# Two aggregation passes with per-block sums in PSUM and one tile in 64 fetched by SyncE

### Which function is being tuned?

```python
def _sage_layer(h, edge_src, edge_dst, W, b, inv_deg):
    msgs = h[edge_src]
    agg = jax.ops.segment_sum(msgs, edge_dst, num_segments=h.shape[0]) * inv_deg
    y = jnp.concatenate([h, agg], axis=1)
    return y @ W + b
...
h = _sage_layer(x, edge_src, edge_dst, W1, b1, inv_deg)
h = jax.nn.relu(h)
h = _sage_layer(h, edge_src, edge_dst, W2, b2, inv_deg)
```

### What was edited?

Each block's sums now accumulate in one of four PSUM banks, by matmuls without start or stop; VectorE only copies a finished block to SBUF and clears its bank. The selection matrices are built by ScalarE, with four `Abs` and one `Relu` for each group of four steps. SyncE announces landed tiles and gives places back, eight groups behind. Of every lap of 64 tiles the last one is left out of GpSimd's gathers (24 tiles in a pass): SyncE reads its 128 row numbers into registers, 16 at a time, and issues one DMA for each row, 8 rows in each of the 16 groups, into one of two places (the ring has 65). Setup writes two further tables, the bank of each step and the last step group of each block. The diff, cut:

```diff
                                  ti[P - 1:P, SJ - 1:SJ]).then_inc(steps_out, 16)
                     sp.dma_start(t.b_d.rearrange("(j a) b -> (a b) j", a=P // CH), bi[:, :],
                                  allow_slow_non_contiguous=True).then_inc(steps_out, 16)
-                    for table, rows_i in ((t.slot_d, slot), (t.need_d, need), (t.last_d, lastuse)):
+                    for table, rows_i in ((t.slot_d, slot), (t.need_d, need), (t.last_d, lastuse), (t.bank_d, bank)):
                         sp.dma_start(table.rearrange("(j p) -> p j", p=P), rows_i[:, :],
                                      allow_slow_non_contiguous=True).then_inc(steps_out, 16)
-                    sp.wait_ge(steps_out, 112)
+                    sp.wait_ge(steps_out, 128)
                     sp.dma_start(tpi[:, :], t.t_d[0:STEPS].rearrange("(j p) -> p j", p=P),
                                  allow_slow_non_contiguous=True).then_inc(near_in, 16)
...
+                    sp.wait_ge(ends_ready, 1)
+                    sp.dma_start(t.end_d.rearrange("(p a) -> p a", a=1), endg[0:NB, :],
+                                 allow_slow_non_contiguous=True).then_inc(tables_out, 16)
                     sp.wait_ge(recs_ready, 1)
...
-                dve.tensor_scalar(slot[:, :], tci[:, :], RING - 1, None, ALU.bitwise_and)
+                link(dve.tensor_scalar(slot[:, :], tci[:, :], RING - 1, None, ALU.bitwise_and))
+                link(dve.tensor_copy(bi[:, :], bf[:, :]))
+                link(dve.tensor_scalar(odd[:, :], tci[:, :], RING.bit_length() - 1, None, ALU.arith_shift_right))
+                link(dve.tensor_scalar(odd[:, :], odd[:, :], 1, None, ALU.bitwise_and))
+                link(dve.tensor_scalar(lap_tile[:, :], slot[:, :], LAP_TILE, None, ALU.is_ge))
+                link(dve.tensor_tensor(odd[:, :], odd[:, :], lap_tile[:, :], ALU.mult))
+                link(dve.tensor_tensor(slot[:, :], slot[:, :], odd[:, :], ALU.add))
+                dve.tensor_scalar(bank[:, :], bi[:, :], SUM_BANKS - 1, None, ALU.bitwise_and)
                 dve.tensor_scalar(need[:, :], tci[:, :], GR.bit_length() - 1, None, ALU.arith_shift_right)
                 link(dve.tensor_copy(fini[:, :], fin[:, :]))
                 link(dve.tensor_scalar(lastuse[:, :], fini[:, :], GR.bit_length() - 1, None, ALU.arith_shift_right))
-                link(dve.tensor_scalar(b128[:, :], bf[:, :], float(P), None, ALU.mult))
-                dve.tensor_copy(bi[:, :], bf[:, :]).then_inc(steps_ready, 1)
+                dve.tensor_scalar(b128[:, :], bf[:, :], float(P), None, ALU.mult).then_inc(steps_ready, 1)
+                link(dve.tensor_tensor(below[:, :], fbc[:, :], tile[:, :], ALU.subtract))
+                link(dve.tensor_scalar(tile[:, :], below[:, :], part[:, 0:1], 0.0, ALU.is_le, ALU.add, accum_out=upto[:, :]))
+                link(dve.tensor_tensor(ended[:, :], upto[:, :], part[:, :], ALU.add))
+                link(dve.tensor_scalar(ended[:, :], ended[:, :], STEPS - 1.0, None, ALU.min))
+                link(dve.tensor_copy(endi[:, :], ended[:, :]))
+                dve.tensor_scalar(endg[:, :], endi[:, :], GR.bit_length() - 1, None, ALU.arith_shift_right).then_inc(ends_ready, 1)
...
-                def release(n):
-                    last = sp.value_load(lastuse[0:1, bass.ds(n, 1)], min_val=0, max_val=STEPS // GR - 1)
-                    sp.wait_ge(sums_ready, last + 1)
-                    sp.sem_inc(place_free, 1)
+                rows = [sp.alloc_register(f"{tag}_row{i}") for i in range(2 * PART)]
+
+                def load_mine(b, lap):
+                    sp.dma_start(mine[:, b, :], src_rows.rearrange("(a n) -> a n", a=1)[:, bass.ds((lap * RING + LAP_TILE) * P, P)]
+                                 ).then_inc(mine_in[b], 16)
+
+                def fetch(b, part):
+                    if part % 2 == 0:
+                        sp.load(rows, mine[0:1, b, part * PART:(part + 2) * PART])
+                    for i in range(PART):
+                        r = part * PART + i
+                        row = sp.snap(rows[part % 2 * PART + i], min_val=0, max_val=NP - 1)
+                        place = (LAP_TILE + b) * MW
+                        sp.dma_start(msg[r:r + 1, place:place + D], table[bass.ds(row, 1), :]).then_inc(rows_in[b], 16)
+
+                def landed(k, half):
+                    gathers = GR if k < RG - 1 else GR - 1
+                    sp.wait_ge(gathered[k], 16 * gathers * half + 16 * gathers)
+                    sp.sem_inc(tiles_in, 1)
+
+                def half_lap(half, b, g, first, last_lap):
+                    if not last_lap:
+                        load_mine(1 - b, half + 1)
+                    for k in range(RG):
+                        if k == RG - 1:
+                            sp.wait_ge(rows_in[b], 16 * P * g + 16 * P)
+                        landed(k, half)
+                        if k >= BEHIND or not first:
+                            last = sp.value_load(lastuse[0:1, bass.ds(half * RG + (k - BEHIND), 1)],
+                                                 min_val=0, max_val=STEPS // GR - 1)
+                            sp.wait_ge(sums_ready, last + 1)
+                            sp.sem_inc(place_free, 1)
+                        if k < BEHIND:
+                            fetch(b, BEHIND + k)
+                        elif not last_lap:
+                            if k == BEHIND:
+                                sp.wait_ge(mine_in[1 - b], 16 * (g + b) + 16)
+                                sp.sem_inc(go_s, 1)
+                            fetch(1 - b, k - BEHIND)
 
...
-                with sp.Fori(0, LAPS - 1) as g:
+                load_mine(0, 0)
+                sp.wait_ge(mine_in[0], 16)
+                for part in range(BEHIND):
+                    fetch(0, part)
+                half_lap(0, 0, 0, True, False)
+                load_src(0, 2)
+                half_lap(1, 1, 0, False, False)
+                load_src(1, 3)
+                with sp.Fori(1, LAPS - 1) as g:
                     for b in range(2):
-                        for k in range(RG):
-                            release(g * (2 * RG) + (b * RG + k))
+                        half_lap(g * 2 + b, b, g, False, False)
                         load_src(b, g * 2 + (b + 2))
-                for k in range(RG):
-                    release((LAPS - 1) * 2 * RG + k)
+                half_lap(2 * LAPS - 2, 0, LAPS - 1, False, False)
                 load_src(0, 2 * LAPS)
+                half_lap(2 * LAPS - 1, 1, LAPS - 1, False, True)
                 for k in range(REST):
-                    release((2 * LAPS - 1) * RG + k)
+                    landed(k, 2 * LAPS)
...
-                    for i in range(GR):
+                    for i in range(GR if k < RG - 1 else GR - 1):
                         j = k * GR + i
                         pool.indirect_dma_start(
                             msg[:, j * MW:j * MW + D], None, table,
...
-                def lap(g):
+                def release(c, k):
+                    top = act.value_load(newest[0:1, bass.ds(c * KG + k, 1)], min_val=0, max_val=NB - 1)
+                    if k % (EARLY // GR) == 0:
+                        tiles = act.value_load(need[0:1, bass.ds(c * (CH // EARLY) + k * GR // EARLY, 1)],
+                                               min_val=0, max_val=GROUPS - 1)
+                        act.wait_ge(tiles_in, tiles + 1)
+                    act.wait_ge(bank_free, top + 1)
+                    act.wait_ge(sel_built, KG * c + k + 1)
+                    act.sem_inc(sel_ready, 1)
+
+                def build(c, h, k, used):
+                    if used is not None:
+                        act.wait_ge(sums_ready, KG * used + k + 1)
+                    lo = h * CH + k * GR
+                    for i in range(GR):
+                        act.activation(sel[:, lo + i, :], t.iota[:, :], ACT.Abs,
+                                       bias=rel[:, bass.ds(c * CH + (k * GR + i), 1)], scale=-1.0).then_inc(away_ready, 1)
+                    act.wait_ge(away_ready, CH * c + (GR * k + GR))
+                    act.activation(sel[:, lo:lo + GR, :], sel[:, lo:lo + GR, :], ACT.Relu, bias=1.0,
+                                   scale=-1.0).then_inc(sel_built, 1)
+
+                def chunk(n, h, used):
+                    for k in range(KG):
+                        release(n, k)
+                        build(n + 1, 1 - h, k, used)
+
+                def pair(g):
                     for h in range(2):
-                        own.scalar(act, (g * 2 + h, h, g))
-                        for k in range(h * (RG // 2), (h + 1) * (RG // 2)):
-                            act.wait_ge(gathered[k], 16 * GR * g + 16 * GR)
-                            act.sem_inc(tiles_in, 1)
-
-                lap(0)
+                        n = g * 2 + h
+                        own.scalar(act, (n, h, g))
+                        chunk(n, h, n - 1 if not (isinstance(n, int) and n == 0) else None)
+
```

(168 more changed lines are left out.)

### What does the profiler show before the change?

One profiled execution on the slowest core, in us unless ns is written; L12 is line 12 of the kernel. 1 busy time (PEld: TensorE's weight loads), 2 busy tenths in 40 slices (PEclk: granted clock), 3 DMA queues, 4 the chain that ended last, 5 costly groups with the idle time before them and its releaser, 6 DMA issues. The chain is left out here.

```text
span 9303.0 us, 136379 instructions
## 1 busy us (share of the span) xinstructions
PE 4981.6 (54%) x23720; PEld 4235.1 (46%) x23721; DVE 5226.4 (56%) x14857; ACT 3069.6 (33%) x6894; POOL 6343.5 (68%) x6767
## 2 busy tenths in 40 slices
PE   1444434446444444345566666666646666666664
PEld 0333333335444433333455555555425555555552
DVE  5333333334433333336577777777757777777776
ACT  2000000002000000003466666666416666666653
POOL 4777777772777777776577777777217777777761
PEclk8666556657556666667677767777776777777777
DMA  6222222225222222224555555555255555555543
GB/s 124 63 63 63 63 62 62 63 61 170 63 63 61 63 63 63 61 63 122 156 165 161 165 160 165 161 165 161 81 174 163 161 166 161 165 161 165 161 136 111
DMA packets 626359, 1087.90 MB, mean 117 GB/s; under 512 B 211481, under 2 KB 394810, under 8 KB 625870
## 3 DMA queue, kind: packets, MB, share of 16 engines
q0 software_dynamic: 261920, 645.88, 25.0%
q1 hardware_dynamic: 257678, 361.65, 12.6%
q10 hardware_dynamic: 106400, 77.09, 2.8%
HBM read 980.84 MB, written 103.25 MB: 117 GB/s over the span
## 5 line engine op out<-in xcount | busy, mean ns | idle before, releaser
L1494 POOL DMA_INDIRECT conv_kv<-key_value,conv_src x3328 | 3184.5, 957 | 1404.0 <-issue 973.9
L727 POOL DMA_INDIRECT second_msg<-sage_hidden_projected,second_src x1564 | 1491.1, 953 | 625.4 <-issue 473.6
L727 POOL DMA_INDIRECT first_msg<-sage_in,first_src x1564 | 1487.8, 951 | 535.4 <-issue 465.6
L1715 PE MATMUL conv_ps_sums<-conv_kv,conv_sel 128*128 128x136 f32 x6656 | 1302.9, 349 | 542.6 <-DVE sums L1643 501.4
L1701 PE MATMUL conv_ps_query<-query_table,conv_selT 128*128 x6656 | 1358.8, 368 | 268.3 <-issue 150.4
L1715 PEld LDWEIGHTS conv_ps_sums<-conv_kv,conv_sel 128*128 128x128 f32 x6656 | 1135.8, 246 | 676.1 <-DVE sums L1643 658.8
L1701 PEld LDWEIGHTS conv_ps_query<-query_table,conv_selT 128*128 128x128 f32 x6656 | 1195.0, 266 | 356.9 <-issue 342.4
L1643 DVE TENSOR_TENSOR sums<-sums,conv_ps_sums 128x136 f32 x3328 | 972.6, 292 | 462.5 <-PE conv_ps_sums L1715 138.1
L821 PE MATMUL first_ps_sums<-first_msg,first_sel 128*128 x3328 | 727.5, 399 | 669.8 <-ACTq L747 508.5
L1780 ACT ACTIVATE conv_sel<-iota_row,conv_rel 128x128 f32<-128x128 f32 x3328 | 1051.8, 386 | 55.0 <-PE conv_ps_sums L1715 54.3
L821 PE MATMUL second_ps_sums<-second_msg,second_sel 128*128 x3328 | 721.2, 397 | 623.6 <-ACTq L747 452.6
(11 more groups left out here) (238 smaller groups left out, 5069.8 us busy)
## 6 DMA issues: line engine op xcount, KB each, us to landing
conv_place<-place_rows SPq DMA_DIRECT2D x416, 512.0 KB
conv_kv<-key_value,conv_src POOLq DMA_INDIRECT x3328, 2.9
first_msg<-sage_in,first_src POOLq DMA_INDIRECT x1564, 2.5
second_msg<-sage_hidden_projected,second_src POOLq DMA_INDIRECT x1564, 2.5
conv_pen<-run_penalties SPq DMA_DIRECT2D x416, 48.5 KB
sage_own_hidden<-first_own_out ACTq DMA_DIRECT2D x49, 256.0 KB
sage_dense_own<-sage_own_hidden SPq DMA_DIRECT2D x14, 896.0 KB
sage_hidden_transposed<-sage_dense_hid SPq DMA_DIRECT2D x14, 896.0 KB
```

The source lines that it names most:

```text
L727: pool.indirect_dma_start(msg[:, j * MW:j * MW + D], None, table, bass.IndirectOffsetOnAxis(ap=src[:, b, j:j + 1], axis=0)).then_inc(gathe ...
L1494: pool.indirect_dma_start(kv[:, h * CH + j, :], None, t.kv_d, bass.IndirectOffsetOnAxis(ap=src[:, h, j:j + 1], axis=0)).then_inc(gathered[ ...
L1715: last = pe.matmul(sums_of(h, step), sel[:, k % SELG, step % GR, :], kv[:, h * CH + step, DEN:2 * D], start=True, stop=True)
```

### What were the times without the change?

| what | us |
|---|---|
| median of 3 runs (lowest to highest) | 9308.93 (9305.02 to 9310.25) |
| profiled execution's own time | 9304.79 |
| its span | 9303.0 |
| busy in the span: GpSimd, VectorE, TensorE, ScalarE | 6343.5, 5226.4, 4981.6, 3069.6 |
| from the first to the last gather's start, first pass | 185.2 to 2155.3 |
| the same, second pass | 2302.1 to 4271.9 |

### What was predicted before the run?

The prediction took GpSimd's gathers to bound both passes: 9309 - 60 (gathers) - 24 (pass ends) + 16 (setup table) = 9241 us, between 9,205 and 9,330, with faster at 0.73.

### Did it help?

Slower: a run takes 0.81% more time than it did.

The changed kernel takes 9383.53 us (median of 4 runs, 9377.49 to 9385.25) against 9306.98 us before (4 runs): ratio 1.0081, 95% interval 1.0065 to 1.0097. It is slower, by 0.8%.

The account below looks back on a forecast made before the run.

Parts of the forecast that it names:

- GpSimd bounds both passes: Both passes: a gather takes 1.25 us, and 1,564 of them account for 1,953 us of the first pass; the second alike.
- Taking the adds off VectorE: Both passes: VectorE and TensorE keep pace with GpSimd, so removing the adds saves nothing by itself.
- 48 gathers less: Both passes: 24 gathers leave each pass, 2 x 24 x 1.25 = 60 us less.
- SyncE's 8 rows, half a load of row numbers (one load serves two groups) and one release of a ring place: SyncE, per four gathers (5.0 us): rows 2.8, with loads, table read, waits and checks 4.0, leaving 1 us to spare.
- ScalarE's new work: ScalarE, both passes: at most some 30 of the 37 us that a chunk lasts by estimate, so it fits.
- The last gather to the pass's end: Tail of each pass: no adds and no VectorE register loads, 12 us less per pass, 24 in all.
- Setup's further table: Setup: one more table of 4-byte entries; the last such held SyncE for 18.1 us, so 16 us are added.
- The way to the other side: SyncE, both passes: at 0.52 us a row, groups take 5.4, about 9,609 us; with milder lags, chance a fifth.

### Why was the prediction wrong?

The main cause: in the changed kernel SyncE's instruction queue, not GpSimd, sets the pace of the two aggregation passes. A lap of the ring's 64 tiles costs it 83.1 us on average in the first pass (81.6 and 84.8 by turns), where GpSimd's 63 gathers need 78.7 and a lap lasted 80.3 before. With the 16 last-use numbers of a lap read in one load instead of 16, and all else left as it is, the kernel took 9192.1 us: 191 us less than the changed kernel, and 1.2% less than the kernel before. With eight of these numbers in each lap read a second time instead, 0.57 us for each of the 376 added reads, it took 9597.9 us, 214 more than the changed kernel.

- **GpSimd bounds both passes, at 1.25 us for each gather.** Right for the kernel before, and the reason why a shorter SyncE queue brings the gain: with it the passes last 1921 us from first to last gather, 1,539 x 1.249. In the changed kernel as it stands GpSimd waits for ring places, 116 us in the first pass and 145 in the second.
- **Taking the adds off VectorE saves nothing by itself.** Not so. With the new sums, no row fetches and all 1,564 gathers, each pass was 19 us shorter from first to last gather. A gather took 944 ns on average instead of 951 and 953, and none waited for a ring place, where GpSimd had waited 18 us in the first pass and 6 in the second.
- **48 gathers less bring 60 us.** They bring that only where SyncE keeps up. In the kernel with the one load for a lap's numbers both passes together were 97 us shorter: 60 for the gathers, and twice the 19 that come with the new sums.
- **SyncE's 8 rows, half a load of row numbers (one load serves two groups) and one release of a ring place take 4.0 us of the 5.0 that four gathers last.** This is the step that failed: the terms of the rows and of the release were too small. By the changed kernel's queue stamps between 400 and 2000 us, gaps included, a lap spends 55.4 us on its 128 rows, 8.2 on loads of row numbers, 15.5 on 16 releases and 4 on announcements, the loop's turn and the rest: 5.2 us for each of the 16 groups. Eight rows were put at 2.8 us, 0.35 each, and took 3.5, 0.43 each on average (0.42 where nothing came between): every instruction of the three that make a row stands 30 to 50 ns behind the one before, which the single durations (44, 29 and 225 ns) don't show. The release was put at 0.27 us for its table read, with an estimated 0.4 for all waits and checks of the group; it took 0.97, and announcements and the rest 0.25 on top, so 1.22 instead of 0.67. The table read alone went from 0.27 to 0.44 us where it follows a run of DMA issues. The room was smaller, too: a lap's 63 gathers leave 78.7 / 16 = 4.92 us for a group.
- **ScalarE's new work fits.** Right: with the row fetches taken out and the new sums kept, the kernel took 9255.8 us, and no gather waited for a place.
- **The last gather to the pass's end, 12 us less in each pass.** It was 20.8 less in the first and 1.5 in the second. That the sum, 22, comes near the forecast 24 is luck: the forecast rests on the first pass's rows alone, and neither pass is near 12.
- **Setup's further table costs 16 us.** The first pass begins 10.1 us later. The way was as forecast: the table's store held SyncE, and GpSimd's next gathers waited longer, 7.6 us instead of 2.6, for the loads behind it. The size was not. The new store, now the last, held SyncE for 18.6 us, but the two ahead of it got shorter (8.2 to 5.2 us and 18.1 to 11.1), so that four stores took 35.6 us where three had taken 27.0.
- **The way to the other side.** The prediction named it, with a chance of a fifth: at 0.52 us for a row a group of four tiles would take SyncE 5.4 us, more than its gathers, and the kernel 9,609 us. The mechanism came true, the price did not: a row took 0.43 us, and the release, the announcements and the loop's turn made up the rest. With 5.2 us for a group a lap lasts 83.1 us, only 2.8 more than the lap before with its 64 gathers. From first to last gather the passes grew by 43 and 54 us, and the shorter end of the first paid back 21; so the loss stayed at 0.8%.

The turn of SyncE's loop, whose body is two laps written out, is a part of this that the prediction left out: 2.8 us from the branch to the next instruction, where it was 0.2 to 0.3 in the short body before, and 0.23 with the row fetches taken out of the two-lap body. It is 1.4 us a lap; without it a lap would still cost SyncE 81.7 us, more than GpSimd's 78.7. The Trainium skill, "Runtime: NRT & Kernel Launch", section "Instruction fetch mechanics", says that a taken branch whose target lies outside the current window of two pages has to wait until the target's page is fetched. The gaps agree with it, and in the profile's table of DMA queues the instruction queue has 659 packets where it had 322, but no run here changed the body's length alone.

### What carries over to other kernels?

An engine that looks idle has a queue of instructions all the same, and moving DMA issues to it is paid in that queue's time. Count every instruction, with the gap ahead of it, against the pace of the engine to be relieved, and treat a margin of a fifth, built from estimates, as none. If a table is read one number at a time in such a queue, read a batch into registers first: here that alone turned a loss of 0.8% into a gain of 1.2%.

### What did the runs show of the hardware?

- A load of 16 registers from SBUF took SyncE 0.98 us where a release with its own table read stood just ahead, and 1.14 where it did not (in the kernel with the one load for a lap's numbers). A load of a single register took 0.27 us in the kernel before, 0.44 in the changed kernel, where it follows DMA issues, and 0.27 right behind another such load (with some numbers read twice). The Trainium skill, "DMA: Bandwidth & Descriptors", section "Latency and other measured facts", puts the floor of a `tensor_load` at about 600 ns; the single loads here were shorter, and the measurement decides.
- A DMA of one 512-byte row at an address in a register held SyncE's queue for 0.225 us, and 0.42 us with the two register instructions and the gaps ahead of it.
- With VectorE nearly idle in the passes the longest gather was 961 ns, where it had been 1466, and the mean fell by 7 to 10 ns, also with 128 row DMAs in each lap. The trace of the kernel before says which of VectorE's instructions lengthened them. In its first pass 573 gathers overlap a build of selection matrices (a 128x512 comparison in SBUF of 0.69 us); they lasted 965 ns on average, and all 65 gathers over 961 ns are among them. The other 991 lasted 944, also the 331 that overlap one of VectorE's adds. No run took the builds alone off VectorE.
